# Routing: projections ahead of the counts, placing last, scatters one batch later from rings of four; the middle stage gets two buffers and another load order

### Which function is being tuned?

```python
# middle, for each batch b of 512 tokens
x = x + gate_a[b] * (causal_attention @ w_out)
src = layernorm(x) * (1 + cb[b]) + sb[b]
q, k, v = src @ Wq + bq, src @ Wk + bk, src @ Wv + bv
# the full attention over q, k, v gives attn
# routing, for each batch b
x1 = layer_norm(src + attn @ Wo + bo, ln1_g, ln1_b)
keys = (x1 @ router_w + router_b)[..., 0]
expert_idx = jnp.remainder(jnp.floor(keys).astype(jnp.int32), 4)
# experts: each token through its own W1[e], W2[e]
```

### Which lines change?

In the middle stage `att` and `gate` become two buffers each, with a semaphore each; the first attention load is issued ahead of the weights, `w_out` next, and the other weights behind the second attention load; TensorE waits for `w_out` alone before the first projection, and transposes the attention of batch 2 ahead of the normalized batch 0. In routing TensorE projects batch b + 3 ahead of counting batch b; VectorE scales and chooses batch b + 1 ahead of placing batch b; `rows` and `slot_i` become rings of four, `member` two buffers; GpSimd scatters batch b - 1 where it scattered batch b; and the loops of VectorE and GpSimd in this stage are written out for the 16 batches.

```diff
         bv = sb("bv", [P, C])
-        gate = sb("gate", [P, C])
-        att = sb("att", [P, J, C])
+        gate = [sb(f"gate{i}", [P, C]) for i in range(2)]
+        att = [sb(f"att{i}", [P, J, C]) for i in range(2)]
         aT = sb("aT", [P, CB, T])
         y = sb("y", [P, J, C])
...
         def _(sp):
-            for ap, name in ((wo, "w_out"), (wq, "Wq"), (wk, "Wk"), (wv, "Wv")):
-                sp.dma_start(ap[:], d[name].rearrange("(k p) n -> p k n", p=P)).then_inc(weights, 16)
-            sp.dma_start(bv[:], d["rows"][ROWS.index("bv")].partition_broadcast(P)).then_inc(weights, 16)
-
-            def load(b):
-                if not (isinstance(b, int) and b == 0):
-                    sp.wait_ge(yg_done, b)
-                sp.dma_start(gate[:], k.mrows_dram[2, b].partition_broadcast(P)).then_inc(gate_loaded, 16)
-                sp.dma_start(att[:], k.att_dram[b]).then_inc(att_loaded, 16)
+            def load(b, p):
+                if not (isinstance(b, int) and b < 2):
+                    sp.wait_ge(yg_done, b - 1)
+                sp.dma_start(att[p][:], k.att_dram[b]).then_inc(att_loaded[p], 16)
+                sp.dma_start(gate[p][:], k.mrows_dram[2, b].partition_broadcast(P)).then_inc(gate_loaded[p], 16)
+
+            def load_weights(ap, name):
+                return sp.dma_start(ap[:], d[name].rearrange("(k p) n -> p k n", p=P))
 
             def load_modulation(b, p):
                 if not (isinstance(b, int) and b < 2):
...
@@ -1480,18 +1481,22 @@
                 sp.wait_ge(lo_done, NB * b + NB)
                 sp.dma_start(k.parts_dram[b].rearrange("s n p t -> p s n t"), parts[p][:]).then_inc(parts_stored[p], 16)
 
-            load(0)
+            load(0, 0)
+            load_weights(wo, "w_out").then_inc(w_out_loaded, 16)
+            load(1, 1)
             load_modulation(0, 0)
+            for ap, name in ((wv, "Wv"), (wq, "Wq"), (wk, "Wk")):
+                load_weights(ap, name).then_inc(weights, 16)
+            sp.dma_start(bv[:], d["rows"][ROWS.index("bv")].partition_broadcast(P)).then_inc(bv_loaded, 16)
+            load(2, 0)
             load_modulation(1, 1)
-            load(1)
-            load(2)
+            load(3, 1)
             load_modulation(2, 0)
             store_source(0, 0)
-            load(3)
             with sp.Fori(0, rounds - 2) as i:
                 for p in range(2):
                     store_source(2 * i + p + 1, 1 - p)
-                    load(2 * i + p + 4)
+                    load(2 * i + p + 4, p)
                     load_modulation(2 * i + p + 3, 1 - p)
                     store(2 * i + p, p)
...
 
         @block.tensor
         def _(pe):
-            def transpose_attention(b):
-                pe.wait_ge(att_loaded, 16 * b + 16)
+            def transpose_attention(b, i, p):
+                pe.wait_ge(att_loaded[p], 16 * i + 16)
                 if not (isinstance(b, int) and b == 0):
                     pe.wait_ge(aT_done, b)
-                if not (isinstance(b, int) and b < 2):
+                if not (isinstance(b, int) and b < 3):
                     pe.wait_ge(hT_done, b - 1)
-                to_channels(nc, k, psA, att).then_inc(aT_ps, 1)
+                to_channels(nc, k, psA, att[p]).then_inc(aT_ps, 1)
 
...
 
-            def transpose_h(b):
+            def transpose_h(b, copied=None):
                 pe.wait_ge(z_done, b + 1)
-                pe.wait_ge(aT_done, max(min(b + 2, B), 2) if isinstance(b, int) else b + 2)
+                pe.wait_ge(aT_done, copied or (min(b + 2, B) if isinstance(b, int) else b + 2))
...
+            transpose_attention(0, 0, 0)
+            pe.wait_ge(w_out_loaded, 16)
             project_out(0)
-            transpose_attention(1)
+            transpose_attention(1, 0, 1)
             project_out(1)
-            transpose_h(0)
-            transpose_attention(2)
+            transpose_attention(2, 1, 0)
+            transpose_h(0, 3)
             project_out(2)
+            pe.wait_ge(weights, 48)
             round_(0)
             with pe.Fori(1, rounds - 2) as i:
                 round_(i)
...
             copy_attention(0)
             copy_attention(1)
+            copy_attention(2)
             modulate(0, 0)
-            copy_attention(2)
             round_(0)
...
-            residual(0)
+            residual(0, 0, 0)
             normalize(0)
-            residual(1)
+            residual(1, 0, 1)
             normalize(1)
-            residual(2)
+            residual(2, 1, 0)
+            dve.wait_ge(bv_loaded, 16)
             round_(0)
             with dve.Fori(1, rounds - 2) as i:
                 round_(i)
...
         aT = sb("aT", [P, CB, T])
         z = [sb(f"z{i}", [P, J, C]) for i in range(2)]
-        rows = [sb(f"rows_out{i}", [P, J, ROW]) for i in range(2)]
+        RING_ROWS = 4
+        rows = [sb(f"rows_out{i}", [P, J, ROW]) for i in range(RING_ROWS)]
         key, key_f, above = sb("key", [P, J]), sb("key_f", [P, J]), sb("above", [P, J])
         key_i, expert_i, expert_f = sb("key_i", [P, J], I32), sb("expert_i", [P, J], I32), sb("expert_f", [P, J])
 
-        member = sb("member", [P, J, NE], BF16)
+        member = [sb(f"member{i}", [P, J, NE], BF16) for i in range(2)]
         before_bf, ones_bf = sb("before_bf", [P, P], BF16), sb("ones_bf", [P, P], BF16)
         place = sb("place", [P, J, NE])
         slot = sb("slot", [P, J])
-        slot_i = [sb(f"slot_i{i}", [P, J], I32) for i in range(2)]
-        pool_pause = sb("pool_pause", [P, 4])
+        slot_i = [sb(f"slot_i{i}", [P, J], I32) for i in range(RING_ROWS)]
+        pool_pause = sb("pool_pause", [P, B])
         nxt = k.next_row
         ln1 = Norm(nc, ctx, "rou_ln1")
         minus_one, minus_mean, shift = sb("minus_one", [P, J]), sb("minus_mean", [P, J]), sb("shift", [P, J])
...
 
-            def count(b):
+            def count(b, p):
 
                 pe.wait_ge(member_done, b + 1)
                 pe.wait_ge(slot_done, b)
                 for j in range(J):
                     out = PREFIX[:, j * NE:(j + 1) * NE]
-                    nc.tensor.matmul(out, before_bf[:], member[:, j, :], start=True, stop=(j == 0))
+                    nc.tensor.matmul(out, before_bf[:], member[p][:, j, :], start=True, stop=(j == 0))
                     for earlier in range(j):
-                        nc.tensor.matmul(out, ones_bf[:], member[:, earlier, :], start=False, stop=(earlier == j - 1))
+                        nc.tensor.matmul(out, ones_bf[:], member[p][:, earlier, :], start=False, stop=(earlier == j - 1))
                 for j in range(J):
-                    last = nc.tensor.matmul(TOTAL, ones_bf[:], member[:, j, :], start=(j == 0), stop=(j == J - 1))
+                    last = nc.tensor.matmul(TOTAL, ones_bf[:], member[p][:, j, :], start=(j == 0), stop=(j == J - 1))
...
 
             def round_(i, rest=B):
                 for p in range(2):
-                    count(2 * i + p)
                     if rest - p > 3:
                         project_out(2 * i + p + 3, i + 1 + p, 1 - p)
+                    count(2 * i + p, p)
 
             project_out(0, 0, 0)
...
 
         @block.gpsimd
         def _(pool):
-            def scatter(b, p, spare):
+            def scatter(b):
                 pool.wait_ge(slot_done, b + 1)
 
-                nc.gpsimd.tensor_tensor(pool_pause[:, spare:spare + 1], k.eps[:, 0:1], k.eps[:, 0:1], ALU.add)
+                nc.gpsimd.tensor_tensor(pool_pause[:, b:b + 1], k.eps[:, 0:1], k.eps[:, 0:1], ALU.add)
                 for j in range(J):
-                    nc.gpsimd.indirect_dma_start(k.rows_dram, bass.IndirectOffsetOnAxis(ap=slot_i[p][:, j:j + 1], axis=0),
-                                                 rows[p][:, j, :], None).then_inc(scattered[p], 16)
+                    nc.gpsimd.indirect_dma_start(k.rows_dram, bass.IndirectOffsetOnAxis(
+                        ap=slot_i[b % RING_ROWS][:, j:j + 1], axis=0), rows[b % RING_ROWS][:, j, :], None
+                        ).then_inc(scattered[b % RING_ROWS], 16)
 
...
-                    if rest - p > 2:
-                        scale_and_shift(2 * i + p + 2)
-                    scatter(2 * i + p, p, p if rest > 2 else 2 + p)
-
             nc.gpsimd.memset(minus_one[:], -1.0)
             nc.gpsimd.memset(ones[:], 1.0)
-            for p in range(2):
+            for p in range(RING_ROWS):
                 last = nc.gpsimd.memset(rows[p][:, :, ROW_ID:ROW], 0.0)
             last.then_inc(init, 1)
             pool.wait_ge(init, 1)
             scale_and_shift(0)
             scale_and_shift(1)
-            round_(0)
-            with pool.Fori(1, rounds - 1) as i:
-                round_(i)
-            round_(rounds - 1, rest=2)
-            for p in range(2):
-                pool.wait_ge(scattered[p], 64 * rounds)
+            for b in range(B):
+                if b + 2 < B:
+                    scale_and_shift(b + 2)
+                if b >= 1:
+                    scatter(b - 1)
```

(88 more changed lines are left out.)

### Where does the old version spend its time?

One profiled execution on the slowest core, in us unless ns is written; L12 is line 12 of the kernel. 1 busy time (PEld: TensorE's weight loads), 2 busy tenths in 40 slices (PEclk: granted clock), 3 DMA queues, 4 the chain that ended last, 5 costly groups with the idle time before them and its releaser, 6 DMA issues. The chain is left out here.

```text
span 3516.0 us, 59702 instructions
## 1 busy us (share of the span) xinstructions
PE 3217.7 (92%) x17236; PEld 1883.3 (54%) x17237; DVE 2323.5 (66%) x5671; ACT 1628.9 (46%) x2471; POOL 1465.6 (42%) x1848
## 2 busy tenths in 40 slices
PE   7999997998977999998799699999999874999998
PEld 3666664675653444444566333333333363788887
DVE  4656563676866888886466499999999577222222
ACT  2323322553543666666244267767767531233332
POOL 1545444445764444443366511111111066455554
PEclk8999998999997999999799799999999997999999
DMA  2000000002446434341356643333333263444442
GB/s 92 25 22 22 15 16 12 9 12 82 150 161 125 127 113 125 113 126 48 121 202 207 171 137 111 104 110 112 109 115 99 67 208 120 168 147 137 141 146 75
DMA packets 275180, 369.23 MB, mean 105 GB/s; under 512 B 46722, under 2 KB 232178, under 8 KB 275058
## 3 DMA queue, kind: packets, MB, share of 16 engines
q1 hardware_dynamic: 253042, 314.17, 27.7%
q0 software_dynamic: 18176, 50.49, 5.3%
q10 hardware_dynamic: 3840, 3.15, 0.7%
HBM read 249.17 MB, written 128.18 MB: 107 GB/s over the span
## 5 line engine op out<-in xcount | busy, mean ns | idle before, releaser
L1317 DVE TENSOR_REDUCE full_mx<-full_psS 128x1 f32<-128x512 f32 x1024 | 659.7, 687 | 76.0 <-PE full_psS L1170 73.3
L1259 ACT ACTIVATE full_pT<-full_psT 128x1024 f32<-128x1024 f32 x512 | 496.3, 1021 | 215.6 <-PE full_psT L1191 209.7
L1259 ACT ACTIVATE causal_pT<-causal_psT 128x1024 f32<-128x1024 f32 (+3 forms) x512 | 338.7, 710 | 216.3 <-PE causal_psT L1191 215.9
L1170 PE MATMUL full_psS<-full_ks,full_qs 96*128 96x512 bf16 x1024 | 356.5, 390 | 20.9 <-DMA full_ks<-parts_dram 19.0
L1384 POOL TENSOR_SCALAR_AFFINE_SELECT causal_pT<-causal_pT 128x256 f32<-128x256 f32 x512 | 205.0, 406 | 348.7 <-ACT causal_pT L1259 343.0
L1366 POOL DMA_DIRECT2D residual_dram<-x_res x64 | 36.2, 566 | 653.1 <-DMA full_qs<-full_mrow 653.1
L1191 PE MATMUL full_psT<-full_qs,full_ks 98*128 98x512 bf16 x1024 | 306.1, 380 | 0.3
L1317 DVE TENSOR_REDUCE causal_mx<-causal_psS 128x1 f32<-128x384 f32 (+1 forms) x512 | 301.1, 618 | 5.9 <-PE causal_psS L1174 3.3
L1170 PE MATMUL causal_psS<-causal_ks,causal_qs 96*128 96x128 bf16 (+3 forms) x1024 | 273.5, 310 | 22.4 <-DMA causal_ks<-parts_dram 19.4
L1170 PEld LDWEIGHTS full_psS<-full_ks,full_qs 96*128 96x128 bf16 x1024 | 98.7, 97 | 335.1 <-DVE full_mx L1317 221.9
L1202 PE MATMUL full_psO<-full_pT,full_vp 128*32 128x512 f32 x2048 | 272.8, 604 | 0.9 <-ACT full_pT L1259 0.6
(11 more groups left out here) (271 smaller groups left out, 5922.6 us busy)
## 6 DMA issues: line engine op xcount, KB each, us to landing
exp_w<-in_moe_W SPq DMA_DIRECT2D x35, 1024.0 KB, 7.1
parts_dram<-rot_parts SPq DMA_DIRECT2D x16, 1536.0 KB, 6.0
causal_qs<-parts_dram SPq DMA_DIRECT2D x384, 64.0 KB, 2.2
parts_dram<-mid_parts SPq DMA_DIRECT2D x16, 1536.0 KB, 6.0
full_qs<-parts_dram SPq DMA_DIRECT2D x384, 64.0 KB, 2.3
causal_ks<-parts_dram SPq DMA_DIRECT2D x360, 64.0 KB, 2.2
full_ks<-parts_dram SPq DMA_DIRECT2D x360, 64.0 KB, 2.7
exp_rt<-rows_dram SPq DMA_DIRECT2D x35, 260.0 KB, 3.0
```

The source lines that it names most:

```text
L1170: last = nc.tensor.matmul(psS[:, m, 0:seen(qt)], qs[p1][0:KS, h, qt * P:(qt + 1) * P], ks[p1][0:KS, h, 0:seen(qt)], start=True, stop=not b ...
L1259: nc.scalar.activation(pT[:, u % 2, 2 * pr:2 * pr + 2, first_q(u):T], psT[:, pr, :, first_q(u):T], ACT.Exp, scale=HD ** -0.5).then_inc(exp ...
L1317: nc.vector.reduce_max(out, scores, axis=AX.X).then_inc(max_done, 1)
```

### What were the times without the change?

| what | us |
|---|---|
| median of 3 runs | 3517.14 (3515.21 to 3518.5) |
| profiled execution, and its span | 3517.9, 3516.0 |
| middle stage, 1720 to 1940: TensorE busy, granted clock | 207.46 of 220, 1.00 |
| middle stage, 1655 to 1680 and 1680 to 1700: granted clock | 0.72, 0.59 |
| middle stage: attention load issued, its transposes start | 1689.01, 1693.75 |
| middle stage: projection 1 starts, takes | 1696.83, 5.27 |
| routing, 2832 to 2963: VectorE, GpSimd, TensorE busy | 110.72, 98.20, 90.93 of 131 |
| routing: the row id is copied for the first and for the last of 16 batches | 2822.1, 2960.1 |
| routing: scale by `l1_ln1_g` starts in two neighbouring batches | 2869.67, 2877.98 |
| routing: last scatter issue | 2970.55 |

### Faster or slower?

New time over old: 0.992, so faster.

The kernel takes 3488.75 us (median of 4, 3487.66 to 3491.66) against 3517.6 us before: the ratio is 0.992, with a 95% interval from 0.9903 to 0.9938. The profiled execution's span is 3487.1 us, 28.9 us less than the 3516.0 of before.

A forecast was written before the change was run, and what follows sets the result against it. It took TensorE to bound the running middle stage and GpSimd the routing period. From 3517 us it subtracted 17 us (middle stage start) and 6.5 us (routing) for 3493.5 us, predicting 3494 us, range 3485 to 3504.

The forecast's parts named there:

- the start of the middle stage is a chain of loads: Middle stage, first 50 us: attention load first and a second buffer bring the first V product from 1718.0 to about 1701, removing 17 us.
- 4.7 were forecast: Middle stage start: the attention load, issued first at about 1668.8, lands some 4.7 us later.
- projections of 5 to 6 us each: Middle stage start: projection 1 from about 1686 to 1691; projection 2 put at 5 to 6 us.
- nothing moves in the steady part of the middle stage: Middle stage once running: bound by TensorE, busy 207.5 of 220 us at full clock, so no change there.
- rings of four remove VectorE's 10.2 us of waits for scatters: Routing: rings of four remove the 10.2 us that VectorE loses in seven waits for scatters.
- GpSimd holds the period at 8.5 us: Routing: batch period falls from 9.2 to about 8.5 us, set by GpSimd, not VectorE's 8.3; 10.5 us gained.
- the late scatter costs 4 us at the end: End of routing: last batch's scatter comes behind another whole one, about 5 us less 1 us, 4 us back.
- routing gives 6.5 us: Routing stage in total: 10.5 us from the shorter period, with 4 us given back at the end, gives 6.5 us.
- Rival of the forecast: Routing: two of four scatter issues per batch take 1.82 us, GpSimd period 10.2 us, ending at 3520 us; slower given 0.02.

### Why was the prediction right, and which of its terms missed?

The forecast was 3494 us with a range from 3485 to 3504, faster with a chance of 0.95; measured were 3488.75 us against 3517.6. Direction and range held. The main cause is the middle stage's start: with the new middle stage alone the kernel took 3498.59 us against 3518.89, 20.3 us less, of the 28.9 us by which the whole got faster. Three waits for loads at its start give 18.0 us, and TensorE's clock, which these waits had lowered, 7 us more; 3.7 us are given back behind it.

- **Forecast: the start of the middle stage is a chain of loads, and an early attention load and second buffers take 17 us out of it.** The mechanism was right, the size was not: the first V product came 24.4 us earlier. Measured from the stage's first load, which was issued 0.6 us later than before, it went from 49.2 to 24.2 us. The first load to land gives 5.6 us of these 25.0 (its transposes start after 3.4 us; 4.7 were forecast), the two other waits 6.5 and 5.9 us, and TensorE's clock the other 7. With the whole change, but the weights loaded ahead of the first attention load again, the first V product came after 30.6 us and the kernel took 3498.09 us against 3520.11: the early load is the smaller part. The larger is left with the second buffers and the two new orders of TensorE around them, which no run takes apart.
- **The term that was mis-sized: projections of 5 to 6 us each.** I had carried the durations of before (6.41, 5.27, 6.23 us) into the new kernel. Their granted clock had been 0.57, 0.70 and 0.58, because each began at 0.50 behind a wait that the change removes. Without the second and third wait the clock is 1.00 from 1680 to 1700. The projections take 5.49, 3.72 and 3.62 us (the first, still behind a wait, at 0.67), and the second and third set of transposes 1.04 in place of 1.97: 0.9 + 1.6 + 2.6 and twice 0.9 make the 7 us. That it is the clock was shown with the old loads and buffers: with idle products in the waits, and nothing else changed, every projection took 3.72 us, the first V product came 9.3 us earlier after the first load, and the kernel took 3510.5 against 3520.11 us. The Trainium skill, page "TensorE: Matmul & The Clock Gate", section "HAM oscillation — how this bites in real kernels", describes this pattern, a short burst of products, a wait for a DMA, and the next burst at the low clock; these traces agree, with waits of 6.5 and 5.9 us.
- **Forecast: nothing moves in the steady part of the middle stage.** This missed by 3.7 us, in the other direction. The 24.4 us of the first V product are 20.7 at the last. As the start is tighter, VectorE begins the residual of the third batch 3.5 us after the first V product where it began 0.2 us after it. ScalarE, which takes a result of VectorE ahead of the fourth batch's copy, waits 3.59 us for it, and TensorE 3.22 us for the copy. The projection behind that wait then took 5.41 us in place of 3.62, at a clock of 0.68. This second part, 1.8 us, does not always come: with the weights loaded first, TensorE waited 3.21 us at the same place and the projection took 3.72 us.
- **Forecast: rings of four remove VectorE's 10.2 us of waits for scatters, and GpSimd holds the period at 8.5 us.** Right in substance: these waits are gone, the period went from 9.20 to 8.38 us on average and to 8.58 us where GpSimd is never idle. That the figure met so closely is in part luck. The 8.5 us were read from a batch in which one scatter issue took 1.82 us and the arithmetic ahead of the issues 2.7 us; now the issues of a steady batch take 0.96 to 1.04 us and the arithmetic 3.7 us. With the rings alone, and all orders of before, the kernel took 3505.0 us against 3518.89 with a period of 8.24 us: the rings carry all of routing's gain.
- **Forecast: the late scatter costs 4 us at the end.** It costs more: from the last row id copy to the last scatter issue 16.8 us in place of 10.5, so 6.3 us. When the last batch is placed, GpSimd still has all four scatters of the batch before to issue, at 1.27 to 1.35 us each.
- **Forecast: routing gives 6.5 us.** With the new routing alone the kernel took 3513.13 us against 3518.89, 5.8 us less. With the rings alone it took 13.9 us less. So the projections ahead of the counts, the placing last and the late scatters together take back 8.1 us of what the rings give: 6.3 us of it is the longer end, and the rest the longer period; what each order costs was not taken apart. TensorE's waits for members, which they cut from 46.4 to 18.0 us, bought nothing: with the rings alone they are 36.3 us and the kernel is faster.
- **Rival of the forecast: scatter issues of 1.82 us in every batch make the kernel slower, 3520 us.** It did not come about: of the 64 issues only one took longer than 1.1 us (1.76 us, near the stage's end). In the steady batches VectorE's wide instructions now fall on GpSimd's arithmetic and on no issue, and that arithmetic takes about 1 us longer in a batch than in the one the forecast was read from.

The surplus over the forecast, 3517.6 - 3488.75 = 28.9 in place of 23.5 us, is 3.7 us from the middle stage (7.4 more at its start, 3.7 given back), 1.0 us from routing and 0.7 us from elsewhere. In routing's 1.0 us there are 1.9 us at its start, which also came with the old routing (with idle products in the middle stage's waits it was 25.3 us from the first memset to the first row id copy, where the profile before has 27.5) and so are not the change's.

### What carries over to other kernels?

A duration of TensorE read beside a wait is a duration at the clock which that wait left behind: when a change removes the wait, take the durations of the same matmuls from a stretch at full clock (here 3.62 in place of 5.3 to 6.4 us). A ring that removes a wait for a buffer should be tried alone first; orders changed along with it can lengthen the end of the stage, where nothing hides the last batch's work. A new order can move the time for which two engines hold each other up from one instruction to another without removing it, so the engine's whole batch is to be compared and not the one instruction. And when the engine behind the waiting one is nearly as full, the gain ends at that engine's own time for a batch.

### What did the runs show of the hardware?

- Idle matmuls of identity by identity during three load waits took 9.6 us off the kernel (3510.5 against 3520.11 us) with every load at its old place in the program; filled too long, by 11.6 us in all (33.0 in place of 21.4), they gave nothing (3520.54 us).
- One 128x128 product of two float32 tiles shows as two TensorE entries, and 30 of them took 8.82 us behind a wait of 4.5 us (granted clock 0.78 over them); 36 at full clock took 8.20 us, 0.23 us each, while 8 transposes of the same shape took 1.04 us, 0.13 each.
- A small GpSimd operation that starts during a VectorE multiplication or addition over 128x1024 elements ends only after it. A power over 128x4 elements started 0.11 us into such an addition took 2.03 us, and 1.04 us where it had started 0.26 us ahead of the multiplication; a 128x4 product took 1.18 us started 0.10 us into the addition, and 0.26 us clear of it; a scatter issue started 0.24 us into an addition took 1.82 us in place of 0.96.
- TensorE's clock after a wait of 3.2 us was 0.68 over the next 16 matmuls in two traces and 1.00 in a third with the same TensorE instructions around it (5.41 and 3.72 us).
- The Trainium skill, page "SBUF — State Buffer", section "Who interferes with whom", says that a VectorE instruction with two SBUF inputs contends with a GpSimd one that reads SBUF; the traces agree, as both of VectorE's wide instructions in routing read two SBUF tiles and GpSimd's held-up arithmetic reads SBUF too, but no run here changed that overlap alone.
